# A GpSimd memset of 64 columns behind each indirect gather of a graph aggregation

**Profiler page.** One profiled execution on the slowest core, in us unless ns is written; L12 is line 12 of the kernel. 1 busy time (PEld: TensorE's weight loads), 2 busy tenths in 40 slices (PEclk: granted clock), 3 DMA queues, 4 the chain that ended last, 5 costly groups with the idle time before them and its releaser, 6 DMA issues. The chain is left out here.

```text
span 7236.8 us, 103732 instructions
## 1 busy us (share of the span) xinstructions
PE 5115.7 (71%) x21196; PEld 3673.5 (51%) x21197; DVE 4397.8 (61%) x8953; ACT 1742.6 (24%) x4452; POOL 4208.8 (58%) x6887
## 2 busy tenths in 40 slices
PE   1456666666666665499766666666777776999999
PEld 1445555555555554266544444445555554666666
DVE  8987766766676676822465556566666666433333
ACT  7322222222222221322220000001111112433333
POOL 0138888888888886244248888888888885100000
PEclk8668888888888887699887778777777776999999
DMA  1012222222222221312354444444444443100001
GB/s 54 22 45 50 49 48 49 49 50 48 50 49 48 49 49 48 122 58 65 114 150 122 120 122 122 120 124 126 129 129 129 129 128 110 15 9 4 9 4 35
DMA packets 380650, 534.53 MB, mean 74 GB/s; under 512 B 119263, under 2 KB 240118, under 8 KB 380406
## 3 DMA queue, kind: packets, MB, share of 16 engines
q0 software_dynamic: 139648, 299.92, 16.4%
q1 hardware_dynamic: 240886, 233.29, 10.6%
HBM read 475.96 MB, written 56.96 MB: 74 GB/s over the span
## 5 line engine op out<-in xcount | busy, mean ns | idle before, releaser
L871 POOL DMA_INDIRECT got<-table,st_idx x3232 | 3173.5, 982 | 823.1 <-issue 493.4
L946 PE MATMUL ps_sum<-weighted,hot 128*128 128x260 f32 x6464 | 1857.5, 446 | 152.4 <-DVE acc L1020 147.8
L946 PEld LDWEIGHTS ps_sum<-weighted,hot 128*128 128x128 f32 x6464 | 1398.4, 228 | 570.7 <-DVE acc L1020 240.7
L1020 DVE TENSOR_TENSOR acc<-acc,ps_sum 128x260 f32 x1664 | 707.4, 425 | 930.6 <-PE ps_sum L946 777.3
L932 PE MATMUL ps_score<-score_split,hot_t 128*128 x3232 | 252.1, 188 | 1442.0 <-DVE z L1000 1399.3
L932 PEld LDWEIGHTS ps_score<-score_split,hot_t 128*128 128x128 bf16 x3232 | 198.3, 103 | 1620.7 <-issue 1606.9
L1012 DVE TENSOR_TENSOR weighted<-got,ps_weight 128x2048 f32<-128x2048 f32 x404 | 921.5, 2281 | 5.1 <-ACT weighted L911 0.8
L908 ACT ACTIVATE ps_weight<-z 128x32 f32<-128x32 f32 x404 | 81.2, 201 | 3161.6 <-DVE z L1000 3161.6
L878 POOL COPY st_idx<-col_idx 128x1 int32 (+1 forms) x3216 | 658.2, 205 | 21.8
L3054 DVE SCALAR_TENSOR_TENSOR x_res<-ps_yf,comb,x_res 128x256 f32 x392 | 189.8, 484 | 638.7 <-PE ps_yf L2962 638.7
L989 DVE TENSOR_REDUCE row_score<-ps_score 128x64 f32<-128x192 f32 (+1 forms) x404 | 163.5, 405 | 644.1 <-DMA got<-table,st_idx 643.9
(11 more groups left out here) (533 smaller groups left out, 7721.4 us busy)
## 6 DMA issues: line engine op xcount, KB each, us to landing
spread<-row_list SPq DMA_DIRECT2D x404, 256.0 KB
got<-table,st_idx POOLq DMA_INDIRECT x3232
gate_xin<-ball_rows SPq DMA_DIRECT2D x98, 128.0 KB
got_y_e<-y_rows SPq DMA_DIRECT2D x10, 896.0 KB
table<-row_e SPq DMA_DIRECT2D x50, 130.0 KB
ball_rows<-xt SPq DMA_DIRECT2D x10, 640.0 KB, 4.7
mix_xin<-ball_rows SPq DMA_DIRECT2D x49, 128.0 KB
xn_rows<-xs_m SPq DMA_DIRECT2D x49, 128.0 KB, 1.7
```

The costliest lines, as they stand in the source:

```text
L871: pool.indirect_dma_start(got[:, r, k, :], None, table, bass.IndirectOffsetOnAxis(ap=st_idx[:, r, k:k + 1], axis=0))\
L946: last = nc.tensor.matmul(ps_g[:, p % 2, 0:AW], hot[:, r % 2, k, :], weighted[:, r % 2, k, :], start=(k == n * p), stop=(k == n * p + n - 1))
L1020: nc.vector.tensor_tensor(acc[:, ds(b * AW, AW)], acc[:, ds(b * AW, AW)], ps_g[:, p % 2, 0:AW], ALU.add).then_inc(added, 1)
```

**Old kernel.**

- time, median of 3: 7239.48 us (7230.5 to 7240.16)
- profiled execution: 7238.95 us, span 7236.8 us
- gathers (line 871): 3,232, from 492.4 to 6023.6 us of the span
- index copies behind them (line 878): 3,216, 205 ns each
- busy over the span: TensorE 71%, VectorE 61%, GpSimd 58%, ScalarE 24%
- granted TensorE clock, mean: 0.829

**Reference program.**

```python
# layer 0                                            # layer 1
hW = h @ W + b                                       # Wh = (h @ W).reshape(N, HEADS, OUT_CH)
e = leaky_relu(s[row, head] + d[col, head], 0.2)     # e = leaky_relu(Wh_i . a_src + Wh_j . a_dst)
ex = exp(e - segment_max(e, row)[row])               # e = exp(e - max(e))
alpha = ex / segment_sum(ex, row)[row]               # alpha = e / segment_sum(e, row)[row]
out = segment_sum(alpha * hW[col], row)              # h_new = segment_sum(Wh_j * alpha, row) + Wh
...
x = x + gnn0(xn, src, dst) + mix0(xn)
x = x + moe0(layernorm(x))
xn = layernorm(x)
x = x + gnn1(xn, src, dst) + mix1(xn)
x = x + moe1(layernorm(x))
```

**Modification.** Each GpSimd step gets, behind every gather's index copy, a memset of a scratch strip `pause` of 128 partitions x 64 f32 columns that nothing reads. Each memset raises a new semaphore, and ahead of the next index copy GpSimd waits until the memset before it is done. There are as many memsets as index copies, 8 in each step but the last of an aggregation; gathers, copies and the other engines' instructions are as before.

```diff
+PAUSE = 64
...
         st_idx = sb("st_idx", [P, STEP_RING, KT], I32)
+        pause = sb("pause", [P, PAUSE])
...
+        paused = sem("paused")
...
                         if k == 0 and (not first or r == STEP_RING - 1):
                             before = turn if r == STEP_RING - 1 else turn - 1
                             pool.wait_ge(gathered[(r + 1) % STEP_RING], before * (16 * KT) + 16 * KT)
+                        if not (first and r == 0 and k == 0):
+                            pool.wait_ge(paused, j * KT + k)
                         nc.gpsimd.tensor_copy(st_idx[:, (r + 1) % STEP_RING, k:k + 1],
                                               g.col_idx[:, ds((j + 1) * KT + k, 1)]).then_inc(idx_staged, 1)
+                        nc.gpsimd.memset(pause[:, :], 0.0).then_inc(paused, 1)
```

**Predicted.** The prediction took GpSimd to pace both aggregations; 438 us for seven memsets a step and some 10 us for collisions, 448 us on 7239, gave about 7687 us, range 7580 to 7800.

**After the run.** New time over old: 1.0373, so slower.

The kernel became slower: 7506.58 us median of 8 runs (7503.97 to 7508.83) against 7237.84 us (7230.5 to 7240.32), a ratio of 1.0373 (95% interval 1.0362 to 1.0385), or 269 us. The span of the profiled execution grew by as much, from 7236.8 to 7504.6 us.

What follows compares the result with a forecast made beforehand.

Steps and rivals of the forecast that it cites:

- GpSimd sets the pace: Both aggregations: GpSimd is held back by no other engine, buffer or transfer, so added time lengthens them nearly one for one.
- The length of the memset: GpSimd step: a 64-column memset takes about 0.15 us, interpolated between 0.111 us (16 columns) and 0.204 us (128).
- The last memset of a step is hidden: Step's end: the eighth memset runs inside the next gather's 0.78 us wait; if not, about 60 us more.
- The new wait is free: Ahead of each index copy: the wait for the memset before is met during the 0.97 us gather and costs nothing.
- The memset moves the next gather by its whole length: Inside a step: seven memsets each delay the next gather in full, 7 x 0.155 us x 404 = 438 us.
- The gap of 0.15 us ahead of the gather: Inside a step: the gap follows the copy's end whatever the copy's length, so the memset should not disappear in it.
- the rival that the prediction named: Inside a step: the 0.15 us gap is sequencer work beside the memset; cadence stays 1.33 us, time 7240; same: chance 0.04.
- The collisions with VectorE: GpSimd steps: some memsets collide with VectorE, as some copies and gathers do, adding some 10 us.

**Why the prediction had the direction right and the size wrong.**

**The main cause.** GpSimd paces both aggregations, and the memsets lengthen its sequence inside a step: the spacing of gathers grew from 1.349 to 1.4445 us, by 0.0953 us, in 2,796 places, which is 266 of the 269 us measured. With the new wait and its semaphore kept and the memset left out, the kernel took 7246.81 us against 7241.37 without either; with a strip of 1, 64 and 256 columns it lost 83, 269 and 693 us. So it is the memset itself that costs, and the more the longer it is. It costs less than its recorded 0.148 us because its record begins 0.063 us before the copy's ends.

**GpSimd sets the pace: right.** The prediction read this from the idle time before the gathers, nearly none of which was put down to another engine or to a transfer. VectorE's wait for gathered rows then grew from 643.9 to 857.9 us over the span, and the kernel's loss follows the spacing of gathers: 82 us from spacings and 83 measured with one column, 266 and 269 with 64, 704 and 693 with 256 (a single run).

**The length of the memset: right.** It was interpolated at 0.15 us between memsets of 16 and 128 columns, and is 0.148 us.

**The last memset of a step is hidden: right.** The prediction expected the eighth memset to run inside a wait of 0.78 us. With only the memset behind the last index copy of each step, the kernel took 7246.42 us against 7241.37, a ratio of 1.0008 (0.9999 to 1.0018). The next gather waits there for the copy's signal, and the memset runs meanwhile: with all eight memsets in place the spacing of gathers at the 402 step boundaries went from 2.0057 to 2.0160 us.

**The new wait is free: right.** GpSimd waits ahead of each index copy until the memset before is done. With that wait kept, its semaphore raised by GpSimd's sequencer and the memsets left out, the ratio to the kernel before was 1.0009 (0.9999 to 1.0018). With the memsets in place the idle time before the copies was 21.9 us in all, against 21.2 before.

**The memset moves the next gather by its whole length: wrong.** This is the step that failed. The sum added 0.155 us to each of seven gathers in a step; the measured mean was 0.095 us, and 438 us of the sum came out as 266. (2 of the 438 us come from counting 404 steps where 402 have memsets.) The prediction took it that the memset starts when the copy's record ends. The traces show the memset starting 0.13 us after the copy's start, while the copy is recorded for 0.19 us, so the first 0.063 us of the memset, in the median, lie inside the copy's record: 0.064 us with 1 column, 0.063 with 64 and with 256. What the memset adds is its length less this stretch, with small corrections: with 64 columns the median record is 0.146 us, the gap ahead of the gather is 0.011 us longer and the gather's own record 0.006 us, 0.146 - 0.063 + 0.011 + 0.006 = 0.100 us, and the median spacing grew by 0.101 us (from 1.325 to 1.426). The mean grew by a little less, 0.095 us, since fewer copies and gathers ran long.

The rest of a longer memset counts nearly in full. Of mean records of 0.098, 0.148 and 0.309 us, with 1, 64 and 256 columns, 0.069, 0.053 and 0.057 us did not show in the mean spacing, about the same stretch however long the memset is. A fixed share being hidden is out: the share that counted was 30%, 64% and 82%.

The gap of 0.15 us ahead of the gather, behind a copy of any length, was read rightly: it stands behind the memset too, at 0.15 us with one column and 0.17 us with 64 and 256. So the rival that the prediction named, a memset that disappears in this gap and leaves the time at 7240 us, did not come about. The part of the memset that is hidden lies at its other end, beside the copy.

The Trainium skill, Perfetto Trace Analysis, section "GPSIMD Engine Instruction", says that the recorded span of a GpSimd instruction isn't to be relied on and that one should "time them by the start-to-start spacing of consecutive instructions". The traces here agree: of 475.0 us of memset records 59 lie in the waits at the step boundaries (402 x 0.148 us), and the other 416 became 269 us of longer spacings inside the steps, pauses included. The GPSIMD Engine Reference of the Trainium skill, section "2.1 Instruction dispatch", says that an instruction's completion holds back whoever waits on its semaphore but not the next GpSimd instruction; the memset's start 0.06 us before the copy's recorded end is in keeping with that. Which part of the copy is still running in that time, and whether the memset's own work begins where its record begins, no run here shows: the cause of the overlap stays open, its size does not.

**What could have been read before.** The trace of the kernel before had the price of one more short instruction in it, at the end of each aggregation, where the last step's gathers have no copy between them (timeline of GpSimd):

```profile
6011.53 0.97 POOL L871 DMA_INDIRECT got<-table,st_idx  x1 [0.15 <-issue]
6012.51 0.19 POOL L878 COPY st_idx<-col_idx 128x1 int32<-128x1 int32 x1
6012.86 0.97 POOL L871 DMA_INDIRECT got<-table,st_idx  x1 [0.15 <-issue]
6013.83 0.19 POOL L878 COPY st_idx<-col_idx 128x1 int32<-128x1 int32 x1
6014.81 0.97 POOL L871 DMA_INDIRECT got<-table,st_idx  x1 [0.78 <-POOL st_idx L878]
6016.08 0.95 POOL L871 DMA_INDIRECT got<-table,st_idx  x1 [0.30 <-issue]
6017.33 0.95 POOL L871 DMA_INDIRECT got<-table,st_idx  x1 [0.30 <-issue]
```

Without a copy between them gathers follow each other in 1.25 us (6016.08 to 6017.33), with one in 1.33 us (6011.53 to 6012.86). A copy recorded at 0.19 us adds 0.08 us. So one more instruction need not add its recorded length here, and a look at two spacings would have said so. It would not have given the size: what the copy saves lies in the gap, which is 0.30 us behind a gather and 0.15 us behind a copy, and not in an overlap of records; and a memset of one column, recorded at 0.10 us, added 0.03 us.

**The collisions with VectorE: a small term with the wrong sign.** The prediction added 10 us for memsets lengthened by work of VectorE, as it took some long copies and gathers to be. Only 12 of the 3,216 memsets were recorded at over 0.2 us. Gathers recorded at over 1.05 us and copies at over 0.25 us had 71 us in excess of their median length before and 57 us after. That VectorE lengthens them was read from rows of GpSimd alone and is likely but not shown: 96 of the 193 long copies before ran beside VectorE's instruction that makes `hot_t`, and of the 3,025 others 78 did.

**What to carry to other kernels.**

On an engine that paces a stage, price one more instruction by the change in the spacing of starts, not by its recorded duration: here a memset of 0.148 us cost 0.095 us inside a step, and about 0.01 us where the next gather waited for a signal anyway. Look in the trace of before for a place where the same sequence runs with one instruction fewer, as the two ends of these aggregations had, and take the difference; it says whether records add up, and roughly what one more instruction costs. An instruction put into the idle time of a semaphore wait on the pacing engine can be almost free: a memset of 0.31 us still went into an idle time of 0.78 us, and how a longer one fares, no run here shows.

**What the runs showed of the hardware.**

- The record of a GpSimd memset began 0.13 us after the start of a one-column copy that was recorded for 0.19 us, at each of three lengths of memset.
- A memset of 128 partitions by 1, 64 and 256 f32 columns was recorded at 98, 148 and 309 ns on the mean.
- The gap between an instruction's recorded end and the next gather was 0.30 us behind a gather, 0.15 us behind a copy or a memset of one column, and 0.17 us behind a memset of 64 or 256 columns.
- A wait of GpSimd on a semaphore that its own sequencer had raised a gather earlier cost nothing that can be told from noise: 7246.81 against 7241.37 us, ratio 0.9999 to 1.0018. A wait on a memset that had run before the last gather (0.98 us) left the idle time before the copies as it was, 21.9 against 21.2 us over 3,136 copies.
- A gather that waited for the signal of GpSimd's own copy began 0.83 us after the copy's recorded end in the median of 404 (0.78 us in the rows shown), and a memset of 0.31 us ran inside such a wait.
